# Reordering the opening of a fused cross-attention and butterfly feed-forward kernel

### Which function is being tuned?

```python
# x, ctx (32, 128, 256); positions (32, 128) int32; mask (32, 128, 128) int32
def attn(query, keys, values, W_q, W_k, W_v, W_o, query_pos, key_pos, mask):   # 16 heads of 16
    Q, K, V = query @ W_q.T, keys @ W_k.T, values @ W_v.T                      # split in heads
    scores = jnp.einsum('bhqd,bhkd->bhqk', Q, K) * scale
    dist = (query_pos[:, :, None] - key_pos[:, None, :]).astype(scores.dtype)
    bias = -_slopes(NUM_HEADS)[None, :, None, None] * dist[:, None, :, :]
    scores = jnp.where(mask[:, None, :, :] == 0, -jnp.inf, scores + bias)
    m = jnp.max(scores, axis=-1, keepdims=True)
    e = jnp.exp(scores - m)
    attn = e / (1.0 + jnp.sum(e, axis=-1, keepdims=True))
    return jnp.einsum('bhqk,bhkd->bhqd', attn, V) ... @ W_o.T
def ffn(x):
    h = x @ W_exp + b_exp                      # 256 -> 1024
    h = gelu(butterfly(h, up_weights) + up_bias)
    return butterfly(h, down_weights) @ W_con + b_con + down_bias
x = x + attn(layernorm(x), ctx, ctx, ..., pos, ctx_pos, mask)
x = x + ffn(layernorm(x))
```

### Which lines change?

Nothing that is computed changes; 24 matmuls of the identity, whose result nobody reads, are added at TensorE's start. The rest is order:

- the tokens of the second group are loaded between the second and third weight, and their norm is made in step -2, ahead of the positions' split; GpSimd's two memsets of the values' ones move behind (one after the first context's split, one to step -1);
- the positions' split is cut in two, the first part at the end of step -2, the second in step -1; the positions of two groups are stored in step -1, those of the other six in step 0, and `posp` moves from the memory of the second stack to that of `down_x`, so that the load of `w_con` waits for the stores;
- the masks are loaded in two halves, in step -2 and step -1, and taken in steps -1 and 0;
- the third context is loaded in step 0, behind the first half of the second group's stacks, instead of in step -1;
- the masked places are counted at the end of step 0 instead of at its start.

```diff
...
 LAG = 2
 UP_TMP, DOWN_TMP = 4, 2
 STACK_DMAS = 8
+WARM_UP = 24
 
 
 FACTOR_AT = [HC * (2 ** (k + 1) - 2) for k in range(BLOCK_STAGES)]
...
         max_rows = sb("max_rows", [PARTS * HEADS, GB, P], BF16)
         exps_0, exps_1, ah, al = region("exps_mem", [((HH, P), F32)] * 2, [((KD, GT), F32R)] * 2)
         exps = [exps_0, exps_1]
-        down_x = sb("down_x", [P, HC, DM])
+        posp, down_x = region("down_mem", [((2, PARTS, GT), BF16)], [((HC, DM), F32)])
         heads_t = [sb(f"heads_t{i}", [P, 512]) for i in range(2)]
         den = sb("den", [P, 2, HEADS])
         recip = sb("recip", [P, 2, HEADS])
...
             [*[((HC, DM), F32R)] * 2, *[((HID_BUFS, GT), F32R)] * 2])
 
 
-        (q_stack_1, k_stack_1, wa, posi, posf, posr, posp, slope, outb, gf, x_res, y_out) = region(
+        (q_stack_1, k_stack_1, wa, posi, posf, posr, slope, outb, gf, x_res, y_out) = region(
             "odd_stack_mem", [stack_, stack_],
-            [((4, KD, DM), F32), ((2, GT), I32), ((2, GT), F32), ((2, GT), F32), ((2, PARTS, GT), BF16), ((2,), F32),
+            [((4, KD, DM), F32), ((2, GT), I32), ((2, GT), F32), ((2, GT), F32), ((2,), F32),
              ((2, DM), F32)],
             [((HID_BUFS, GT), F32), *[((GB, DM), F32)] * 2])
         w_high_part = [w_qh, w_kh, w_vh, w_oh]
...
 
         wa_in = [sem(f"wa_in{w}") for w in range(4)]
         pos_in = sem("pos_in")
-        all_masks_in, mask_ready, masked_full, most_found, masked_ready = (
-            sem(n) for n in ("all_masks_in", "mask_ready", "masked_full", "most_found", "masked_ready"))
+        masks_in = [sem(f"masks_in{half}") for half in range(2)]
+        mask_ready, masked_full, most_found, masked_ready = (
+            sem(n) for n in ("mask_ready", "masked_full", "most_found", "masked_ready"))
         small_in = sem("small_in")
         wc_in = sem("wc_in")
         wet_in = sem("wet_in")
...
                     sp.dma_start(x_all.rearrange("p b n -> p (b n)")[:, bass.ds(GB * DM * g, GB * DM)],
                                  x[bass.ds(g, 1)].rearrange("g p n -> p (g n)")).then_inc(x_in[n_round], 16)
 
+                def load_masks(half):
+                    batches = slice(BATCHES // 2 * half, BATCHES // 2 * (half + 1))
+                    sp.dma_start(all_masks[:, batches].rearrange("p b n -> p (b n)"),
+                                 masks[:, BATCHES // 2 * P * half:BATCHES // 2 * P * (half + 1)]).then_inc(masks_in[half], 16)
+
                 def load_ctx(g):
                     sp.dma_start(ctx_raw.rearrange("p k n -> p (k n)"), ctx_t[bass.ds(g, 1)].rearrange("g p n -> p (g n)"))\
                         .then_inc(ctx_in, 16)
...
                             sp.wait_ge(pos_stored, 32)
                         if g.start == 1:
                             sp.wait_ge(w_split, 4)
+                            sp.wait_ge(bias_ready, 1)
+                            sp.wait_ge(pos_split, 1)
+                            load_ones(1)
+                        if g.start == 2:
                             sp.wait_ge(pos_stored, 64)
-                            load_ones(1)
                     for side in range(2):
                         wait_apart(sp, parts_stored[2 * side + half], 16 * (g.n + 1))
                     if attend is not None:
...
                 def step(butterfly, maxima, attend, project, value):
                     if attend:
                         move_max(attend, GB - 1)
-                    if project and project.start + 1 < G and (attend or not maxima):
+                    if project and project.start + 1 < G and (attend or value and not maxima):
                         load_x(project.n + 1, (project.start + 1) % 2)
                     if project and project.start == 0:
-                        sp.dma_start(all_masks.rearrange("p b n -> p (b n)"), masks).then_inc(all_masks_in, 16)
+                        load_masks(0)
                     if butterfly == "up blocks":
 
                         sp.wait_ge(bank_full[0][1], use(0, "query", value) + 1)
...
                         sp.dma_start(wet[:], w_exp_t).then_inc(wet_in, 16)
                     if value:
                         store_parts(value, (2, 3))
+                    if value and value.start == 0:
+
+                        sp.wait_ge(pos_split, 1)
+                        store_positions(0, 2)
                     if maxima:
                         move_max(maxima, 0)
                     if maxima and not attend:
...
                     if value:
                         load_stacks(value, attend, 0)
                     if maxima and not attend:
+                        for half in range(2):
+                            sp.wait_ge(ctx_split[half], project.n)
+                        load_ctx(project.n)
                         load_x(project.n + 1, (project.start + 1) % 2)
                     if maxima and attend:
                         move_max(maxima, 1)
                     if maxima and maxima.start == 1:
+                        sp.wait_ge(pos_stored, 64)
                         sp.dma_start(down_x[:], w_con).then_inc(wc_in, 16)
                     if value:
                         load_stacks(value, attend, 1)
                     if maxima:
                         move_max(maxima, 2)
                     g = project
-                    if g and g.start + 1 < G:
+                    if maxima and not attend:
+                        store_positions(2, G)
+                    if project and project.start == 1:
+                        load_masks(1)
+                    if g and g.start + 1 < G and g.start != 1:
                         for half in range(2):
                             wait_apart(sp, ctx_split[half], g.n + 1)
                         load_ctx(g.n + 1)
-                    if project and project.start == 0:
-
-                        sp.wait_ge(pos_split, 1)
-                        store_positions(0, 2)
                     if g:
 
                         for half in range(2):
                             wait_apart(sp, stack_in[g.start % 2][half], 16 * STACK_DMAS * round_of(g))
                         store_parts(g, (0, 1))
-                    if project and project.start == 1:
-                        store_positions(2, G)
                     if maxima and maxima.start == 0:
                         sp.wait_ge(masked_ready, 1)
                     if butterfly == "up blocks":
...
                     sp.dma_start(wa[:, w], w_attn[:, w]).then_inc(wa_in[w], 16)
                     if w == 0:
                         load_ctx(0)
+                    if w == 1:
+                        load_x(1, 1)
                 sp.dma_start(posi[:], pos).then_inc(pos_in, 16)
                 for t, src in ((slope, slopes), (outb, out_bias)):
                     sp.dma_start(t[:], src).then_inc(pos_in, 16)
...
                     keys_ahead = value and not attend
                     if keys_ahead:
                         third_parts(value, (2, 3))
-                    if project and not maxima:
+                    if project and not value:
                         norm_rstd(pool, project.n)
+                    if value and value.start == 0:
+                        nc.gpsimd.memset(values[1][:], 1.0).then_inc(ones_ready, 1)
                     for u in range(GB):
                         for i in ((0, 1), (2, 3), (4, 5), (6, 7))[u]:
                             mix_pool(butterfly, maxima, i)
...
                     mix_pool(butterfly, maxima, 2 * GB)
                     if butterfly == "products":
                         norm_rstd(pool, G)
-                    if project and project.start == 0:
-                        for r in range(2):
-                            nc.gpsimd.memset(values[r][:], 1.0).then_inc(ones_ready, 1)
                     if project:
 
                         wait_apart(pool, ctx_high, 2 * project.n + 1)
                         nc.gpsimd.tensor_tensor(cl[:, 0], ctx_raw[:, 0], ch[:, 0].bitcast(F32), ALU.subtract)\
                             .then_inc(ctx_split[0], 1)
+                        if project.start == 0:
+                            nc.gpsimd.memset(values[0][:], 1.0).then_inc(ones_ready, 1)
+                            norm_rstd(pool, 1)
                         third_parts(project, (0, 1))
 
                 opening(step)
...
                         take_blocks(0)
                     if value:
                         if value.start < 2:
-                            act.wait_ge(ones_ready, 2)
+                            act.wait_ge(ones_ready, value.start + 1)
                         take_values(value, 0)
                     if value and butterfly != "up blocks":
                         take_values(value, 1)
...
                     nc.vector.tensor_tensor(w_low_part[w][:], wa[:, w], w_high_part[w][:].bitcast(F32), ALU.subtract)\
                         .then_inc(w_split, 1)
 
-                def split_positions():
+                def take_masks(n):
+
```

(50 more changed lines are left out.)

### What did one profiled run look like?

The page is one execution under the profiler, slowest core; times in us unless marked ns, Lnnn a source line. Parts: engine busy times, 40 slices in busy tenths (PEclk is TensorE's granted clock), DMA queues, the critical chain, the costliest instruction groups (busy, mean ns, idle before and its releaser), DMA issues. The chain is left out here.

```text
span 508.1 us, 11114 instructions
## 1 busy us (share of the span) xinstructions
PE 457.7 (90%) x4208; PEld 386.3 (76%) x4208; DVE 314.9 (62%) x644; ACT 286.6 (56%) x533; POOL 185.8 (37%) x323
## 2 busy tenths in 40 slices
PE   0849869999999999998988796999999999999996
PEld 0646647978878797886866565899999999998995
DVE  5857749686896968679397354435455464446342
ACT  2433246677776877766595653555645455555451
POOL 4244325177585867734085320203031120303010
PEclk9978979999999999999997998999999999999999
DMA  8789797978759494868800000001101010101011
GB/s 252 254 250 238 231 225 237 273 225 219 219 173 242 135 243 140 219 198 280 229 5 5 0 3 3 1 1 41 41 0 41 0 41 0 41 0 41 1 41 43
DMA packets 28927, 61.36 MB, mean 121 GB/s; under 512 B 5090, under 2 KB 22242, under 8 KB 25314
## 3 DMA queue, kind: packets, MB, share of 16 engines
q1 hardware_dynamic: 28884, 60.77, 41.7%
HBM read 42.80 MB, written 17.56 MB: 119 GB/s over the span
## 5 line engine op out<-in xcount | busy, mean ns | idle before, releaser
L1379 PEld LDWEIGHTS psum<-attend_mem,attend_mem 128*128 128x128 f32 x768 | 97.9, 191 | 3.3
L1379 PE MATMUL psum<-attend_mem,attend_mem 128*128 128x256 f32 x768 | 100.2, 283 | 0.0
L1333 DVE TENSOR_TENSOR attend_mem<-odd_stack_mem,attend_mem 128x512 fp32r<-128x512 f32 x64 | 48.3, 755 | 83.3 <-ACT attend_mem L1319 83.3
L1367 PE MATMUL psum<-project_mem,value_mem 128*128 128x512 f32 x384 | 96.3, 392 | 1.4 <-PEq L473 1.4
L1318 ACT ACTIVATE odd_stack_mem<-psum,hid_bias 128x512 f32<-128x512 f32 x64 | 44.1, 690 | 86.7 <-PE psum L1367 85.2
L847 DVE TENSOR_REDUCE neg_max<-psum 128x4 f32<-128x512 f32 x128 | 81.3, 679 | 16.8 <-PE psum L1046 16.3
L1367 PEld LDWEIGHTS psum<-project_mem,value_mem 128*128 128x128 f32 x384 | 69.0, 189 | 13.8 <-issue 1.6
L1299 POOL TENSOR_TENSOR odd_stack_mem<-x_all,bias_sum 128x1024 f32<-128x1024 f32 x8 | 19.2, 2400 | 155.1 <-DMA out_x<-odd_stack_mem 134.4
L700 ACT ACTIVATE exps_mem<-psum 128x512 f32<-128x512 f32 x128 | 69.0, 594 | 5.7 <-PE psum L1046 5.7
L628 POOL TENSOR_TENSOR project_mem<-project_mem,project_mem 128x512 bf16<-128x512 f32 x32 | 37.6, 1186 | 29.8 <-ACT project_mem L740 29.8
L1046 PE MATMUL psum<-odd_stack_mem,odd_stack_mem 102*128 102x128 bf16 (+1 forms) x512 | 42.5, 223 | 6.3 <-DMA odd_stack_mem<-pos_scr 3.1
(11 more groups left out here) (113 smaller groups left out, 756.0 us busy)
## 6 DMA issues: line engine op xcount, KB each, us to landing
part_scr<-project_mem SPq DMA_DIRECT2D x32, 384.0 KB, 4.0
attend_mem<-part_scr SPq DMA_DIRECT2D x16, 384.0 KB
odd_stack_mem<-part_scr SPq DMA_DIRECT2D x16, 384.0 KB
x_all<-in_x SPq DMA_DIRECT2D x8, 512.0 KB, 4.6
project_mem<-in_ctx_t SPq DMA_DIRECT2D x8, 512.0 KB, 6.3
attend_mem<-part_scr SPq DMA_DIRECT2D x16, 256.0 KB
odd_stack_mem<-part_scr SPq DMA_DIRECT2D x16, 256.0 KB
out_x<-odd_stack_mem SPq DMA_DIRECT2D x8, 512.0 KB, 2.8
```

What stands on the lines that cost most here:

```text
L1333: nc.vector.tensor_tensor(gl[:, buf], gf[:, buf], gh[:, buf].bitcast(F32), ALU.subtract)\
L1367: last = nc.tensor.matmul(HB[c % HID_BUFS], w[:, k, cols], t[:, k, :], start=(n == 0), stop=(n == 5))
L1379: last = nc.tensor.matmul(Y[b // 2][:, (b % 2) * DM:(b % 2 + 1) * DM], t[:, c % HID_BUFS, tok], w[:, c, :], start=(c == 0 and i == 0 and b ...
```

### How fast was the old version?

| what | value |
|---|---|
| median of 3 runs | 505.62 us (505.28 to 510.02) |
| the profiled execution's own time | 509.96 us |
| its span | 508.1 us |
| TensorE busy | 457.7 us (90%) |
| VectorE busy | 314.9 us (62%) |
| ScalarE busy | 286.6 us (56%) |
| GpSimd busy | 185.8 us (37%) |
| mean granted TensorE clock | 0.968 |

### What was expected?

TensorE is busy nearly all the time late, so only the opening, waiting on VectorE and DMA, can pay: some 6 us won, partly lost waiting for the context, net 4 to 5 us; 505.6 less 5 gives 500.5 us, range 496.5 to 505.0.

### Did it help?

The kernel now needs 1.2% more time.

The kernel after took 512.31 us (median of 4 executions, 512.22 to 513.75), the kernel before 506.0 us (4 executions, 505.28 to 510.02). The ratio is 1.0121, 95% interval 1.0081 to 1.0161: slower by 6.3 us.

What follows compares the result with a forecast made beforehand.

Steps and rivals of the forecast that it cites:

- the context's wait: Step 1's scores wait for ScalarE's split of the late third context; start about 65.5 us, rest of the 6 us lost.
- strongest way to the other side: Third context and second mask half land late, step 1 starts 3 us later, stacks queue: 510 us; slower given 0.05.
- the 4 to 5 us of transfers: Before the second group's scores: six groups' positions and third context move behind the stacks' first half, estimated 4 to 5 us.
- the 3.13 us: Row read as the second group's scores starting at 70.12 us, 3.13 us after a stack row is asked for.
- 505.6 less 5: Final sum: kernel before less the upper end of the net 4 to 5 us, given as 500.5 us.
- first scores 6 us earlier: Opening: head, busy TensorE and earlier second norm together start the first scores some 6 us earlier.
- The head: Kernel start: first group's norm without GpSimd's memsets beside it, about 2 us off, some given back to a token load.
- The early norm: Second group's norm one step earlier: only part of its transposes' 4.91 us wait comes off; queries still wait for positions.
- The filler matmuls: First query products: TensorE kept busy from the start, 1 to 2.4 us off their 5.46 us.

### Why was the prediction wrong?

The prediction was 500.5 us, 496.5 to 505.0; the kernel took 512.31 us, slower by 1.2%.

**The main cause.** The change loads the third context (512 KB) one step later, in step 0, behind the first half of the second group's stacks, where the DMA engines are full (busy share 0.98 to 1.06 in every five microseconds from 60 to 80 us) until step 1 has what it needs. In the kernel after the load took 9.05 us from its issue at 63.22 us to its split (ScalarE's cut into a high and a low part) at 72.27 us, for which ScalarE had waited 3.59 us; step 1 started at 75.54 us instead of 66.08 us. In the kernel before, this edit alone raised the time from 504.83 to 513.14 us, more than the whole change did. Some 3 us of that arise far behind the opening, where unchanged kernels scatter as well: at the same score matmuls of a late step of the pipeline (the late scores) that kernel was 4.49 us behind the kernel before (259.27 against 254.78 us), and the kernel after 5.92 us (260.70 us). So the load gives about three quarters of what the change loses in the opening. With the load put back in the kernel after, its ratio to the kernel before fell from 1.0121 to 1.0049 in ten executions, though an eleventh took 514.86 us. With the load in the same step but ahead of the stacks ScalarE waited for nothing, the second group's scores waited 4.78 us for their stacks instead, and the time was 513.45 us. So it is the bytes in the full stretch, and not their place in its order, that cost. On each DMA engine, says the Trainium skill's page "DMA: Bandwidth & Descriptors", section "Queues, rings and completion order", descriptors are consumed in ring order. The traces agree: whichever of the two transfers was asked for second was the one waited for, ScalarE 3.59 us for the context or TensorE 4.78 us for the stacks.

**The step that failed: the context's wait.** The prediction saw that ScalarE would wait for the context, and behind it the scores of step 1, and then sized that wait at no more than the few microseconds won ahead of it: it put step 1 at 65.5 us, where the trace has 75.54 us. Even its strongest way to the other side, at 510 us, had step 1 only 3 us later than before; it was 9.46 us later. It took the 4 to 5 us of transfers that move behind the stacks as a gain for the stacks, left out the 1 MB of masks that moves ahead of them (asked for at 43.52 instead of 8.55 us), and did not count when the context would then be issued and land. It also misread a row: the 3.13 us ahead of the second group's scores are how long TensorE stood, not the time since their stacks were asked for, which was 11.95 us (from 58.17 to 70.12 us). (Its 505.6 less 5 is 500.6, a slip without weight.) The numbers were there. SyncE issues in order, and in the kernel before the first half of these stacks was asked for from 58.17 us on and took about 4.6 us to issue, so the context could not be issued ahead of some 63 us. Ahead of it stood about 1.6 MB of stacks (two sides of 384, 256, 128 and 24 KB), 7 us at the 232 GB/s of that stretch. That puts its landing, by an estimate from these figures, at some 67.5 us at the earliest (58.2 us, 7.0 us for the stacks, 2.3 us for its own 512 KB), and step 1 another 3.3 us behind it, as 72.27 to 75.54 us shows: 70.8 us, already 4.7 us later than before. The load was there only at 72.27 us; what held it for the other 4.8 us isn't shown. ScalarE had split the context at 62.78 us before the change. A transfer of the kernel before that seems early isn't slack when the queue behind it is full.

**The second step that failed: first scores 6 us earlier.** They came 1.53 us earlier, at 44.59 instead of 46.12 us, and 0.80 us earlier than in a second trace of the kernel before (45.39 us). The head was right: the first norm fell from 3.83 to 1.38 us without the memsets beside it, and the first key products started 2.91 us earlier. The early norm did work for the transposes (4.61 us earlier). But the prediction named the positions on VectorE only as what holds the second group's queries, and gave VectorE's moved work no price on the way of the first keys and stacks. The kernel before did the positions' split from 17.29 to 22.47 us, while TensorE made queries and keys. In the kernel after this room holds the second norm, which took 3.08 us beside GpSimd instead of 1.38 us, and the positions come behind it, so that the first keys' rests (what is left of the keys without their high part) start at 25.94 us, where they had started at 25.77 us. The positions for two groups are stored at 31.37 us, SyncE waits 1.7 us for that store to land, and the stacks are asked for at 34.15 us, 1.40 us later than at 32.75 us before. The 2.9 us of TensorE's lead were thus gone on VectorE by 26 us. By the trace, the 1.53 us that the first scores still won are about the time from 44.30 to 46.12 us, in which the kernel before counted the masked places ahead of them. That it is the positions that hold the stacks was also seen with the keys' rests put ahead of them (and the context's load put back), in one execution: the rests came 2.12 us earlier, the positions' end later, and the stacks were asked for at 36.60 us.

**The filler matmuls.** Forecast: 1 to 2.4 us off the first queries. No gain is shown. Without the filler they took 5.46, 4.82 and 4.68 us in three traces (two of the kernel before, one of it with the context's load moved alone); with it they took 4.33 to 5.46 us in seven, 4.58 us in the kernel after. The 5.46 us of the kernel before, from which the forecast was made, was the longest of its kind: 455 ns for each of the twelve, where the key products behind the queries of the kernel after took 243 ns each. In the kernel after the filler ended at 9.92 us and the queries began at 13.71 us; in between TensorE did 1.04 us of transposes and then stood 2.91 us. The granted clock from 10 to 20 us was 1.00 in the three traces without the filler and 0.66 or 0.83 in the seven with it.

**What wasn't in the prediction: the count in the middle of step 0.** The change moves the count of masked places from ahead of the first scores, where it took 1.8 us from 44.30 us on, to between the two halves of the value product of step 0, where it took 2.8 us from 63.80 us on. This did not decide the time: with the count behind the queries instead, these came 4.97 us earlier, ScalarE's wait for the context grew from 3.59 to 8.75 us, and the time was 513.09 us.

**What stays open.** With the context's load put back the kernel took 508.34 us in ten executions and 514.86 us in an eleventh, not less than before, and two traces of it differ by 4.5 us at the first transposes of attended heads, around 80 us. The first scores there came 2.2 us earlier than before in one trace and at the same time in the other, with a granted clock of 0.66 to 0.84 in most stretches of ten microseconds from 10 to 80 us in both. Why the changed opening scatters more than the one before (79.38 and 80.38 us at the same place), and how much of the 3.5 us by which this kernel is slower than the kernel before is that, isn't shown. The other parts of the change were not run by themselves, apart from the count's place and VectorE's order. One that the trace points at is the second half of the masks: VectorE takes it at 56.23 us, for 1.22 us, in the middle of step 0, and the transposes of the next tokens waited 1.85 us for VectorE and started at 58.84 us, where they had waited 0.72 us and started at 57.86 us. Nor is it shown why the stretch from the late scores to the feed-forward part takes 57.4 to 58.4 us in three traces and 60.4 to 61.6 us in seven.

### What carries over to other kernels?

Where one engine issues all transfers in order into a full stretch, moving a load behind others moves it by the whole queue: add issue time and the bytes ahead of it, and compare its landing with the moment of first use in the kernel before. 512 KB in a stretch at a DMA share of 1.0 are paid by whoever waits last; they must go to a stretch with room or stay early. And work moved ahead on a second engine is only free while that engine has room: a lead of 2.9 us of TensorE was spent on VectorE within 8 us. Last, a forecast made from one row of one trace needs the scatter of that row: the 5.46 us on which the filler's gain was counted were 4.68 us in another execution.

### What did the runs show of the hardware that was not expected?

The same VectorE operation depends strongly on what GpSimd does beside it. Four norm instructions took 1.38 us alone, 3.83 us beside GpSimd's memsets (before) and 3.08 us beside its subtractions (after); a cast of 128x1024 to bf16 took 0.69 us, and 3.28 us beside a subtraction's end and a memset of 1.80 us. The Trainium skill, page "SBUF — State Buffer", section "Who interferes with whom", says that VectorE in its two-port modes, which such operations can enter, and GpSimd block each other for whole instructions. The trace agrees: the cast of 3.28 us began at 26.83 us, GpSimd was in a subtraction until 27.81 us and in the memset until 29.56 us, and the cast ended at 30.11 us, 0.55 us behind that, where its own time is 0.69 us.

Two executions of one program can part in the opening by as much as a change is worth: a first query product of 4.58 or 5.46 us was followed by first scores at 43.88 or 46.05 us, by heads' transposes at 80.60 or 85.14 us, and by times of 509.90 or 514.86 us. That the first delay causes the last isn't shown; with the count of the masked places moved as well the kernel had a first query product of 5.31 us and its heads' transposes at 79.58 us. Such a difference is kept: from the heads' transposes to the scores of a late step ten traces of eight versions took 175.2 to 176.6 us. And a later stretch can outweigh a change: two executions of the unchanged kernel were 0.89 us apart at 255 us and 4.44 us apart at 312 us, with a granted clock of 1.00 in one and down to 0.70 in the other between 270 and 300 us.
